# Routing to experts in 13 groups of eight tiles, without an engine loop

**Profile.** How to read it: one execution, slowest core, us unless ns; L and a number is a source line. 1 busy time by engine, 2 the same in 40 slices (tenths; PEclk the granted TensorE clock), 3 DMA queues, 4 the chain that set the end, 5 groups by cost and what they waited for, 6 DMA issues and landing times. The chain is left out here.

```text
span 3650.2 us, 73793 instructions
## 1 busy us (share of the span) xinstructions
PE 2989.8 (82%) x27030; PEld 2629.9 (72%) x27030; DVE 1954.2 (54%) x4983; ACT 1331.6 (36%) x2996; POOL 957.4 (26%) x1645
## 2 busy tenths in 40 slices
PE   4789888988888878499997377878787777869999
PEld 3677777777777767499997266666566666659999
DVE  3666666666666557533332455656565655444443
ACT  1333333434334421233332144444344444423333
POOL 3323323333233237400001332333232333100000
PEclk8899999999999965599999688989898888889999
DMA  4565665656656443211211455556565656411111
GB/s 114 129 138 128 139 143 122 146 134 137 148 124 139 95 147 109 84 57 57 60 53 54 96 112 119 120 121 123 113 126 111 131 114 126 85 55 53 45 52 39
DMA packets 323505, 383.31 MB, mean 105 GB/s; under 512 B 57346, under 2 KB 293282, under 8 KB 310914
## 3 DMA queue, kind: packets, MB, share of 16 engines
q1 hardware_dynamic: 308738, 358.08, 42.5%
q0 software_dynamic: 9472, 19.38, 1.9%
q10 hardware_dynamic: 4992, 1.82, 0.2%
HBM read 247.55 MB, written 129.76 MB: 103 GB/s over the span
## 5 line engine op out<-in xcount | busy, mean ns | idle before, releaser
L643 DVE TENSOR_REDUCE a_mx<-a_ps_b 128x2 f32<-128x394 f32 (+1 forms) x1024 | 573.3, 565 | 550.4 <-PE a_ps_b L729 541.0
L724 PE MATMUL a_ps_b<-a_KT,a_QT 96*128 96x197 bf16 (+1 forms) x3072 | 375.8, 233 | 348.6 <-DMA a_KT<-scratch 339.6
L453 ACT ACTIVATE a_probs<-a_ps_c 128x394 f32<-128x394 f32 (+1 forms) x1024 | 501.1, 504 | 434.3 <-PE a_ps_c L729 356.4
L724 PEld LDWEIGHTS a_ps_b<-a_KT,a_QT 96*128 96x128 bf16 (+1 forms) x3072 | 247.3, 110 | 401.2 <-DMA a_KT<-scratch 355.7
L769 PE MATMUL a_ps_work<-a_xs,a_wqk 128*96 128x394 f32 x1280 | 366.1, 427 | 46.9 <-DVE a_rest L625 27.8
L724 PE MATMUL a_ps_c<-a_QT,a_KT 99*128 99x197 bf16 (+1 forms) x3072 | 375.1, 233 | 3.3 <-DMA a_QT<-a_mT 1.9
L769 PEld LDWEIGHTS a_ps_work<-a_xs,a_wqk 128*96 128x96 f32 x1280 | 239.3, 203 | 114.7 <-DVE a_rest L625 55.1
L729 PE MATMUL a_ps_b<-a_mask_q,a_ident_b 128*128 128x256 bf16 (+1 forms) x1024 | 315.3, 308 | 0.0
L729 PE MATMUL a_ps_c<-a_mask_k,a_ident_b 128*128 128x256 bf16 (+1 forms) x1024 | 309.7, 302 | 0.0
L724 PEld LDWEIGHTS a_ps_c<-a_QT,a_KT 99*128 99x128 bf16 (+1 forms) x3072 | 211.8, 109 | 100.3 <-issue 59.9
L395 POOL TENSOR_TENSOR a_parts<-a_rest,a_parts 96x788 bf16<-96x788 f32 x128 | 204.8, 1600 | 186.3 <-ACT a_parts L477 186.1
(11 more groups left out here) (182 smaller groups left out, 5722.8 us busy)
## 6 DMA issues: line engine op xcount, KB each, us to landing
scratch<-a_parts SPq DMA_DIRECT2D x384, 147.8 KB, 4.1
a_QT<-scratch SPq DMA_DIRECT2D x384, 147.8 KB, 4.7
a_KT<-scratch SPq DMA_DIRECT2D x384, 147.8 KB, 3.7
a_patches<-in_patches SPq DMA_DIRECT2D x99, 480.0 KB, 4.2
h_attn<-a_y SPq DMA_DIRECT2D x128, 96.0 KB
e_x<-sorted_x SPq DMA_DIRECT2D x37, 288.0 KB, 2.8
sorted_y<-e_y SPq DMA_DIRECT2D x37, 288.0 KB, 2.2
f_h<-h_attn SPq DMA_DIRECT2D x33, 288.0 KB, 3.0
```

What stands on the lines that cost most here:

```text
L453: nc.scalar.activation(dst[:, heads[0]:heads[0] + n], ps_c[k % 2][0:size, 0:n * width].rearrange("p (h q) -> p h q", h=n), ACT.Exp, scale= ...
L643: nc.vector.tensor_reduce(mx[0:size, g, t, heads[0]:heads[0] + n], ps_b[k % 2][0:size, 0:n * width].rearrange("p (h q) -> p h q", h=n), AX ...
L724: mm(bank[0:l1 - l0, n * width:(n + 1) * width], left[0:depth, hd, at + l0:at + l1], right[0:depth, hd, at + r0:at + r1], start=(n == 0), ...
```

**Old kernel.**

| what | before |
|---|---|
| median of three runs | 3655.77 us (3652.24 to 3657.53) |
| the profiled execution's time | 3652.06 us |
| its span | 3650.2 us |
| PE, DVE, ACT, POOL busy, whole span | 82%, 54%, 36%, 26% |
| PE / DVE / POOL busy from 1400 to 1420 us | 16.41 / 14.70 / 15.44 us of 20 |
| granted TensorE clock from 1320 to 1540 us | 0.50 |

**Computes.**

```python
h = h + _L0_attn_ref(_layernorm(h, axis=-1), ...)
h = h + _L0_ffn_ref(_layernorm(h, axis=-1), Wg, bg, W1, b1, W2, b2)
...
def _L0_ffn_ref(x, Wg, bg, W1, b1, W2, b2):
    gate_logits = jnp.einsum('bte,en->btn', x, Wg) + bg
    top = jnp.argmax(gate_logits, axis=-1)
    h = jax.nn.gelu(jnp.einsum('bte,neh->nbth', x, W1) + b1[:, None, None, :], approximate=False)
    y = jnp.einsum('nbth,nhe->nbte', h, W2) + b2[:, None, None, :]
    onehot = jax.nn.one_hot(top, N_EXP, dtype=x.dtype)
    return jnp.einsum('nbte,btn->bte', y, onehot)
```

**Modification.** A group is eight tiles, so that there are 13 groups, of which the last has three tiles. All buffers by tile grow from four to eight, the transposed rows take four PSUM tensors of 4 x 128 columns in place of two, and each engine's steps are written out in full (16 steps) in place of the loop. Semaphore targets are scaled to match. The last group's VectorE and TensorE work covers all eight places.

```diff
+BATCH = 8
...
-    groups = -(-TILES // 4)
+    groups = -(-TILES // BATCH)
...
-        ps_x = [psum(f"ps_x{n}", [P, 512]) for n in range(2)]
+        ps_x = [[psum(f"ps_x{c}{n}", [P, 4 * P]) for n in range(BATCH // 4)] for c in range(2)]
...
-                wait_apart(sp, xn_done, 4 * (i - 3), passed_sp)
+                wait_apart(sp, xn_done, BATCH * (i - 3), passed_sp)
...
-            pipeline(pool, groups, DEPTH, ROUTE_LEAD, step, 4)
+            for s in range(groups + DEPTH - 1):
+                step(s, s % 4)
...
-                    wait_apart(pool, scattered, 64 * i, passed_pool)
-                    for j in range(4):
+                    wait_apart(pool, scattered, 16 * BATCH * i, passed_pool)
+                    for j in range(BATCH):
...
-                        nc.scalar.copy(xT[:, c], ps_x[c][0:KC]).then_inc(xt_done, 1)
+                        for n in range(BATCH // 4):
+                            nc.scalar.copy(xT[:, c, 4 * P * n:4 * P * (n + 1)], ps_x[c][n][0:KC]).then_inc(xt_done, 1)
...
-                    for j in range(4):
+                    for j in range(BATCH):
 
                         mm(ps_r[:, j * EXPERTS:(j + 1) * EXPERTS], before[:], onehot[:, j], start=True, stop=(j == 0))
                         for q in range(j):
                             mm(ps_r[:, j * EXPERTS:(j + 1) * EXPERTS], ones[:], onehot[:, q], start=False, stop=(q == j - 1))
```

More of the change, by code:

```diff
@@ L1175, in route_phase @@
 def route_phase(nc, name, passed, h_in, sorted_x, index, tables, w, resident):
-    groups = -(-TILES // 4)
-    LAST_ROWS = [max(0, min(P, IMG * TOK - (4 * (groups - 1) + j) * P)) for j in range(4)]
+    groups = -(-TILES // BATCH)
+    LAST_ROWS = [max(0, min(P, IMG * TOK - (BATCH * (groups - 1) + j) * P)) for j in range(BATCH)]
     index_all, table = index
@@ L1194, in route_phase @@
         ident = sb("ident", [P, P])
-        neg_half = sb("neg_half", [P, 4])
+        neg_half = sb("neg_half", [P, BATCH])
         wg = sb("wg", [KC, 2, EXPERTS])
-        bg = sb("bg", [P, 4, EXPERTS])
-        valid = sb("valid", [P, 2, 4])
+        bg = sb("bg", [P, BATCH, EXPERTS])
+        valid = sb("valid", [P, 2, BATCH])
         base = sb("base", [P, EXPERTS])
@@ L1205, in route_phase @@
         zeros = sb("zeros", [P, TS // P, D])
[L1206 to L1223, removed]
+        h = [sb(f"h{u}", [P, BATCH, D]) for u in range(4)]
+        stats = sb("stats", [P, BATCH, 6])
+        mv = sb("mv", [P, 2, BATCH, 2])
+        veps = sb("veps", [P, BATCH])
+        rstd = sb("rstd", [P, 2, BATCH])
+        xn = [sb(f"xn{u}", [P, BATCH, D]) for u in range(4)]
+        xT = sb("xT", [KC, 2, BATCH * P])
+        logits = sb("logits", [P, BATCH, EXPERTS])
+        top = sb("top", [P, BATCH])
+        eq = sb("eq", [P, BATCH, EXPERTS])
+        at_top = sb("at_top", [P, BATCH, EXPERTS])
+        taken = sb("taken", [P, EXPERTS - 1, BATCH])
+        onehot = sb("onehot", [P, BATCH, EXPERTS], BF16)
+        rows = sb("rows", [P, BATCH, EXPERTS])
+        picked = sb("picked", [P, BATCH, EXPERTS])
+        row = sb("row", [P, BATCH])
+        row_i = [sb(f"row_i{u}", [P, BATCH], I32) for u in range(2)]
         count = sb("count", [P, EXPERTS])
@@ L1232, in route_phase @@
         total2 = sb("total2", [1, tiles])
-        row_all = sb("row_all", [P, 4 * groups])
-        moved = sb("moved", [P, EXPERTS - 1, 4 * groups])
+        row_all = sb("row_all", [P, BATCH * groups])
+        moved = sb("moved", [P, EXPERTS - 1, BATCH * groups])
         base_i = sb("base_i", [1, EXPERTS], I32)
-        ps_x = [psum(f"ps_x{n}", [P, 512]) for n in range(2)]
+        ps_x = [[psum(f"ps_x{c}{n}", [P, 4 * P]) for n in range(BATCH // 4)] for c in range(2)]
         ps_g = psum("ps_g", [P, 512])
@@ L1270, in load @@
                 wait_apart(sp, h_in_sem, 16 * i, passed_sp)
-                wait_apart(sp, xn_done, 4 * (i - 3), passed_sp)
+                wait_apart(sp, xn_done, BATCH * (i - 3), passed_sp)
                 if isinstance(i, int) and i == groups - 1:
-                    at = 4 * i * P
+                    at = BATCH * i * P
                     for j, n in enumerate(LAST_ROWS):
@@ L1277, in load @@
                 else:
-                    src = h_in[bass.ds(4 * P * i, 4 * P)] if not isinstance(i, int) else h_in[4 * P * i:4 * P * (i + 1)]
+                    src = h_in[BATCH * P * i:BATCH * P * (i + 1)]
                     sp.dma_start(h[p][:], src.rearrange("(k p) d -> p k d", p=P)).then_inc(h_in_sem, 16)
@@ L1285, in step @@
                     load(s + 1, (u + 1) % 4)
-                if isinstance(s, int) and s < ROUTE_LEAD:
+                if s < ROUTE_LEAD:
                     for dst, src in pieces[s::ROUTE_LEAD]:
                         sp.dma_start(dst, src).then_inc(experts_in, 16)
-            pipeline(sp, groups, DEPTH, ROUTE_LEAD, step, 4)
+            for s in range(groups + DEPTH - 1):
+                step(s, s % 4)
             sp.wait_ge(experts_in, 16 * len(pieces))
@@ L1319, in step @@
                 if i is not None:
-                    wait_apart(pool, mv_done, 4 * (i + 1), passed_pool)
+                    wait_apart(pool, mv_done, BATCH * (i + 1), passed_pool)
                     wait_apart(pool, rstd_done, i, passed_pool)
@@ L1323, in step @@
                     pool.wait_ge(veps_done, i + 1)
-                    at_least(pool, xn_done, 4 * (i - 1))
+                    at_least(pool, xn_done, BATCH * (i - 1))
                     nc.gpsimd.tensor_tensor(rstd[:, p % 2], veps[:], neg_half[:], ALU.pow).then_inc(rstd_done, 1)
@@ L1335, in step @@
                                                      in_=xn[p][0:n, j], in_offset=None).then_inc(scattered, 16)
-            pipeline(pool, groups, DEPTH, ROUTE_LEAD, step, 4)
-            pool.wait_ge(scattered, 64 * (groups - 1) + 16 * sum(n > 0 for n in LAST_ROWS))
+            for s in range(groups + DEPTH - 1):
+                step(s, s % 4)
+            pool.wait_ge(scattered, 16 * BATCH * (groups - 1) + 16 * sum(n > 0 for n in LAST_ROWS))
         @block.scalar
@@ L1348, in step @@
                     for c in range(2):
-                        nc.scalar.copy(xT[:, c], ps_x[c][0:KC]).then_inc(xt_done, 1)
-            pipeline(act, groups, DEPTH, ROUTE_LEAD, step, 4)
+                        for n in range(BATCH // 4):
+                            nc.scalar.copy(xT[:, c, 4 * P * n:4 * P * (n + 1)], ps_x[c][n][0:KC]).then_inc(xt_done, 1)
+            for s in range(groups + DEPTH - 1):
+                step(s, s % 4)
         @block.vector
@@ L1364, in step @@
                 if i is not None:
-                    wait_apart(dve, mv_done, 4 * i, passed_dve)
+                    wait_apart(dve, mv_done, BATCH * i, passed_dve)
                     last = isinstance(i, int) and i == groups - 1
                     dve.wait_ge(h_in_sem, 16 * i + 16 * sum(n > 0 for n in LAST_ROWS) if last else 16 * (i + 1))
-                    for j in range(4):
+                    for j in range(BATCH):
                         nc.vector.bn_stats(stats[:, j], h[p][:, j]).then_inc(stats_done, 1)
-                    wait_apart(dve, stats_done, 4 * (i + 1), passed_dve)
+                    wait_apart(dve, stats_done, BATCH * (i + 1), passed_dve)
                     wait_apart(dve, veps_done, i - 1, passed_dve)
-                    wait_apart(dve, xn_done, 4 * (i - 1), passed_dve)
-                    for j in range(4):
+                    wait_apart(dve, xn_done, BATCH * (i - 1), passed_dve)
+                    for j in range(BATCH):
                         nc.vector.bn_aggr(mv[:, p % 2, j], stats[:, j]).then_inc(mv_done, 1)
@@ L1385, in step @@
                     dve.wait_ge(gate_ps, i + 1)
-                    pick(tt(logits[:], ps_g[:, 0:4 * EXPERTS].rearrange("p (j n) -> p j n", j=4), bg[:], ALU.add))
+                    pick(tt(logits[:], ps_g[:, 0:BATCH * EXPERTS].rearrange("p (j n) -> p j n", j=BATCH), bg[:], ALU.add))
                     pick(nc.vector.tensor_reduce(top[:], logits[:], AX_X, ALU.max))
-                    pick(tt(eq[:], logits[:], top[:, :, None].broadcast_to([P, 4, EXPERTS]), ALU.is_equal))
-                    pick(tt(at_top[:], eq[:], valid[:, int(isinstance(i, int) and i == groups - 1), :, None].broadcast_to([P, 4, EXPERTS]), ALU.mult))
+                    pick(tt(eq[:], logits[:], top[:, :, None].broadcast_to([P, BATCH, EXPERTS]), ALU.is_equal))
+                    pick(tt(at_top[:], eq[:], valid[:, int(isinstance(i, int) and i == groups - 1), :, None].broadcast_to([P, BATCH, EXPERTS]), ALU.mult))
                     at_least(dve, rank_ps, i)
@@ L1400, in step @@
                     dve.wait_ge(rstd_done, i + 1)
-                    at_least(dve, scattered, 64 * (i - 3))
-                    for j in range(4):
+                    at_least(dve, scattered, 16 * BATCH * (i - 3))
+                    for j in range(BATCH):
```

(43 more changed lines are left out.)

**Outcome.** Change in run time: -0.38%.

| | before | after |
|---|---|---|
| median, 17 runs each | 3658.27 us (3648.46 to 3662.39) | 3643.42 us (3634.71 to 3655.96) |
| ratio | | 0.9962 (95%: 0.9952 to 0.9972) |
| span of the profiled execution | 3650.2 us | 3647.7 us |
| routing, first GpSimd instruction to first load of the expert phase | 1314.62 to 1528.94: 214.3 us | 1319.75 to 1522.42: 202.7 us |
| its fill: to the first scatter | 24.4 us | 35.3 us |

The ratio is 13.9 us less (10.2 to 17.6). The two spans differ by only 2.5 us, since in the profiled execution of after the part ahead of routing ended 5.1 us later and the part behind it took 4.0 us longer; single executions of one kernel lie up to 21 us apart. So the stages are compared, not the spans: routing is 11.7 us shorter, which lies inside the timed interval.

The account below looks back on a forecast made before the run. TensorE was to take over from GpSimd as routing's limit: first scatter at 1353, twelve periods of 13.1 us (157) and three issues (3.7) end at 1513.7 against 1519.1 us. Predicted 3649 us, 3637 to 3660.

Parts of the forecast that it names:

- GpSimd paces the groups of four, at 7.04 us each: Routing, scatter to scatter: issues and small addition 5.25 us, power 1.04, waiting for earlier scatters to land 0.75.
- GpSimd needs 12.2 to 12.6 us for eight: Routing, GpSimd per eight tiles: 7.04 plus at most 5.25 us for four more issues, plus power growth, against 14.1.
- the allowed 1.04: Routing, power on GpSimd: grows by at most 1.04 us for eight tiles, but eats the 0.75 us landing wait.
- TensorE then needs 13.1 us and takes over: Routing, TensorE per eight tiles: 32 gate matmuls x 0.223, 16 transposes x 0.24, four ScalarE copies x 0.53 us.
- The first scatter comes 14 us later after a longer fill: Routing's start: 6.6 us more TensorE work on the first group, 2 on the second's transposes, rest larger loads and statistics.
- The sum of 5 to 7 us: Routing's last scatter ends some 5 to 7 us earlier, at 1513.7 us against 1519.1.
- The loop costs nothing worth counting: Routing: the dropped loop shows no cost worth counting, so its removal adds no gain.
- The rival, that only the longer fill is left: Routing: matmuls' waits for one-hot rows don't hide, period stays 14.1 us, about 3664 us; slower given 0.14.

**Why the prediction was right in direction and half the size.**

The main cause of the measured outcome: what GpSimd does per group beside its scatter issues, the wait until earlier scatters have landed and the addition and power, is paid 13 times in place of 25, and a payment for eight tiles costs less than two for four. A group of eight takes 12.2 to 12.3 us on GpSimd where two groups of four took 14.1, and from the first group to the last the scatters take 154.0 us in place of 176.7. A fill longer by 10.9 us is paid against it. The kernel was measured at 0.9962 of its time, 13.9 us less (10.2 to 17.6), and the routing stage in the trace is 11.7 us shorter.

- *GpSimd paces the groups of four, at 7.04 us each.* Right. With groups of four and only the group before the last waited for, the period fell to 6.5 us, the train of scatters to 155.7 us, and the kernel to 0.9947 of its time.
- *GpSimd needs 12.2 to 12.6 us for eight.* Right: 12.2 to 12.3 where no landing is late. The power grew by 0.63 us, less than the allowed 1.04, and covers the ordinary landing.
- *TensorE then needs 13.1 us and takes over.* This step failed. TensorE's periods averaged 12.01 us, under GpSimd's 12.84 (154.0 / 12). Half-clock durations had been carried over, but the granted clock rose for part of the gate matmuls, and 32 of them took 5.46 to 6.99 us in place of 7.14. Even a period wholly at half the clock took 12.60 us, less than the forecast 13.1 and than 12.84, though more than the 12.2 that GpSimd needs when no landing is late. With half of the gate matmuls left out GpSimd's period was still 12.65 us, and TensorE idled 34.4 us for VectorE. That the forecast period was only 0.26 us too long is luck: it was meant for TensorE, while the true pace came from GpSimd's 12.2 us and three late landings, of 3.53, 2.61 and 1.85 us, which the prediction did not count.
- *The first scatter comes 14 us later after a longer fill.* The mechanism was right, the term too large: measured from the start of routing it was 10.9 us.
- *The sum of 5 to 7 us.* The fill was 3.1 us and twelve periods 12 x 0.26 = 3.1 us better than forecast, which turns the forecast 5.4 us (1519.1 to 1513.7) into 11.6; the trace shows 11.7.
- *The loop costs nothing worth counting.* Nearly so: written out, with groups of four, routing is 1.8 us shorter, and the kernel was timed at 0.9986 (0.9976 to 0.9997). The other 9.8 us of the stage come from the size of the group.
- *The rival, that only the longer fill is left.* It would have needed a period of 14.1 us; TensorE waited once, for 1.9 us, for one-hot rows. Its price was also summed too high: 1353 + 12 x 14.1 + 3.7 = 1525.9 us is 6.8 us later than 1519.1, which makes about 3663 us and not 3664.

How much of the gain is the landing wait: with that wait taken out in both, groups of eight need 194.3 us for the stage and groups of four 193.1. The train is still 11.1 us shorter with eight, as the addition and the power cost less per tile, but the fill gives 12.1 us back. With the wait in place the train was 21.2 us shorter with eight than with four, written out, so the wait makes about 10 us of that, and it is what leaves a net gain. Two semaphores remove it at the old size, where the stage gained 21.2 us from before against 11.7; in the time, 0.9947 (0.9931 to 0.9963) against 0.9962 (0.9952 to 0.9972), the two are not told apart.

What stays open: why some landings are late. The changed kernel shows waits of 3.53, 2.61 and 1.85 us. In these rows of its busy time by stretch (PE, PEld, DVE, ACT, POOL busy, granted clock, DMA share, GB/s) the first lies ahead of a punctual landing, the second and the last ahead of late ones, and the third around another punctual one:

```profile
1364.00:1367.50 3.50, 2.52 (x51) 2.44 (x50) 3.01 (x14) 2.04 (x4) 2.90 (x4) 0.50 0.52 148
...
1389.00:1395.00 6.00, 5.02 (x39) 4.94 (x36) 4.07 (x23) 1.36 (x3) 2.70 (x3) 0.50 0.57 168
...
1420.00:1423.00 3.00, 3.00 (x16) 2.92 (x17) 1.34 (x9) 0.00 (x0) 2.72 (x3) 0.50 0.10 33
...
1431.00:1436.00 5.00, 5.00 (x25) 4.91 (x25) 1.70 (x12) 0.00 (x0) 2.89 (x4) 0.50 0.73 234
```

The DMA engines were 57% and 73% busy where a landing was late and 10% where it was not, but also 52% ahead of the punctual scatter at 1367.52. So the share of busy time does not tell the late ones from the others. That other traffic makes them late, the loads of the next groups or the zeros written to the same tensor from 1427.67 us, is a guess; no run moved it.

**What to carry to other kernels.**

A larger batch divides what is paid per batch and lengthens the fill: count both, here 22.7 us won and 10.9 us lost. Before making a batch larger to hide a wait, see whether the wait itself is needed so early; letting one more group be in flight, with a semaphore for each, gave at the old size as much in time as the larger batch with the same wait taken out, 0.9947 against 0.9949. The Trainium skill, DMA: Bandwidth & Descriptors, section "Why a DMA increments its semaphore by 16 and not by 1", asks for one semaphore per DMA in flight, since early increments of a later one can fill the count of an earlier. Here the scatters of a group share a semaphore, but only their full count is waited for, and two groups in flight never share one; no run here shows what a shared one would do.

**What the runs showed of the hardware that was not expected.**

The granted TensorE clock does not follow the busy share of a stretch alone. The rows below are busy time by stretch again. First after, then groups of eight with half the gate matmuls, then groups of four with two semaphores:

```profile
1400.00:1420.00 20.00, 17.99 (x168) 17.51 (x166) 13.94 (x69) 4.08 (x8) 13.92 (x16) 0.59 0.46 138
```

```profile
1380.00:1400.00 20.00, 13.74 (x141) 12.53 (x141) 13.06 (x73) 4.08 (x8) 15.05 (x16) 0.59 0.49 148
```

```profile
1390.00:1410.00 20.00, 17.91 (x118) 16.39 (x118) 15.84 (x89) 3.20 (x6) 16.31 (x19) 0.50 0.40 120
```

With groups of eight the mean clock of the stretch lies above 0.50, the lower of its two levels (1.2 and 2.4 GHz), with TensorE busy 17.99 us of 20 and also with only 13.74; with groups of four and 17.91 us it stayed at 0.50. Two shorter rows of after show a rise and a fall:

```profile
1413.50:1417.00 3.50, 2.47 (x57) 2.38 (x53) 3.13 (x14) 2.04 (x4) 2.59 (x4) 0.99 0.49 128
1417.00:1419.75 2.75, 2.75 (x15) 2.75 (x15) 1.90 (x13) 0.00 (x0) 2.14 (x3) 0.50 0.89 302
```

TensorE had just ended a group's 16 transposes when the clock rose. While it was up came the ranking matmuls, a pause of 1.03 us for the copies and the first gate matmuls, in which it fell. In that trace there are seven such rises of 3.5 to 3.75 us, each beginning within half a microsecond of the end of a group's 16 transposes, the first at 1341.75 us, ahead of any ranking matmul. They come with the seven groups whose gate matmuls took 5.46 to 6.23 us; the other six groups have no rise and took 6.99. Groups of four, with eight transposes in a row, stayed at 0.50 from 1320 to 1500 us in all three of their traces. Why some groups of eight have no rise no run tells.

The power on GpSimd costs 1.04 us on four columns and 1.67 on eight, by estimate a fixed part of about 0.4 us and 0.16 per column. The same instruction in other phases fits: 0.57 us on one column and 0.88 on three.

A wait can be filed under another name. The loop's form counts its landing waits partly as "issue", which the views of GpSimd's waits show, first before from 1338 us, then groups of four written out from 1339 us, both to 1520:

```profile
POOL sorted_x L1334 <- issue: 30.2, 85, 0.8
POOL sorted_x L1334 <- DMA sorted_x<-r_xn,r_row_i: 15.6, 11, 3.1
```

```profile
POOL sorted_x L1336 <- DMA sorted_x<-r_xn,r_row_i: 23.6, 21, 3.0
POOL sorted_x L1336 <- issue: 23.0, 74, 0.7
```

The sums are alike, 45.8 and 46.6 us, but read by the label alone the landing would seem to cost 15.6 us before.
